# DLRM tower on one core: table lookups by matmul at 512 columns for two groups at once, all ten small tables looked up this way, and each pair of groups' layers put between its grams

**Profiler page.** The page is one execution under the profiler, slowest core; times in us unless marked ns, Lnnn a source line. Parts: engine busy times, 40 slices in busy tenths (PEclk is TensorE's granted clock), DMA queues, the critical chain, the costliest instruction groups (busy, mean ns, idle before and its releaser), DMA issues.

```text
span 382.2 us, 13200 instructions
## 1 busy us (share of the span) xinstructions
PE 335.4 (88%) x6088; PEld 301.5 (79%) x6088; DVE 184.2 (48%) x90; ACT 124.8 (33%) x215; POOL 259.7 (68%) x275
## 2 busy tenths in 40 slices
PE   0788867686799899999799999999999999999995
PEld 0778757676788789889788898889888898888774
DVE  3899990337442297227532497227824396200000
ACT  2343441242223341334233341324222343324211
POOL 4877877777777777777777777777777777760200
PEclk9999995799899999999899999999999999999999
DMA  7766536944422445126421445125432533250400
GB/s 203 174 166 175 147 80 163 283 153 121 117 73 57 156 114 138 51 58 203 132 73 50 157 122 130 57 57 196 109 101 56 190 82 82 92 175 22 161 17 0
DMA packets 31460, 44.86 MB, mean 117 GB/s; under 512 B 17843, under 2 KB 23219, under 8 KB 31406
## 3 DMA queue, kind: packets, MB, share of 16 engines
q1 hardware_dynamic: 22038, 26.32, 22.9%
q0 software_dynamic: 8576, 17.44, 17.2%
q10 hardware_dynamic: 792, 0.26, 0.4%
HBM read 33.50 MB, written 10.49 MB: 115 GB/s over the span
## 4 chain that ended last, share of the span: by engine, by line
PE 56%; POOL 28%; issue 10%; DMA 3%; DVE 2%; ACT 1%; ACTq 0%; DVEq 0%
POOL rows L324 27%; PE look_ps L354 20%; PE mid_ps L392 10%; PE layer_ps L410 10%; PE layer_ps L419 7%; PE mid_ps L366 5%; PE layer_ps L407 3%; DVE match L523 2%; POOL extra L335 2%; DMA rows<-in_table,index 1%; DMA index<-in_index 1%; PE layer_ps L427 1%; ACT hidden L602 0%; ACT hidden L596 0%; ACTq L216 0%
## 5 line engine op out<-in xcount | busy, mean ns | idle before, releaser
L324 POOL DMA_INDIRECT rows<-in_table,index x256 | 248.2, 970 | 81.8 <-issue 75.0
L523 DVE TENSOR_TENSOR match<-look_ids,row_number_ps 125x2048 fp32r<-125x2048 int16 x76 | 172.6, 2286 | 141.5 <-PE look_ps L354 135.4
L354 PE MATMUL look_ps<-match,table_high 125*128 125x256 f32 x608 | 159.9, 299 | 19.3 <-DVE table_low L531 17.5
L354 PE MATMUL look_ps<-match,table_low 125*128 125x256 f32 x608 | 153.7, 289 | 0.0
L354 PEld LDWEIGHTS look_ps<-match,table_high 125*128 125x128 f32 x608 | 120.7, 198 | 24.0 <-issue 14.3
L354 PEld LDWEIGHTS look_ps<-match,table_low 125*128 125x128 f32 x608 | 120.8, 199 | 0.2 <-issue 0.2
L392 PEld LDWEIGHTS mid_ps<-turned 128*32 128x32 f32 x4096 | 46.3, 111 | 18.1 <-issue 14.5
L392 PE MATMUL mid_ps<-turned 128*32 128x27 f32 x4096 | 55.5, 197 | 4.9 <-ACT turned L580 1.5
L366 PE MATMUL mid_ps<-identity,rows 128*128 128x128 f32 x256 | 42.1, 289 | 16.6 <-DMA rows<-in_table,index 14.0
L565 ACT COPY turned<-look_ps 128x512 f32<-128x512 f32 (+1 forms) x40 | 31.8, 795 | 71.7 <-PE look_ps L354 71.7
L576 ACT COPY turned<-mid_ps 128x512 f32<-128x512 f32 x64 | 42.7, 673 | 26.2 <-PE mid_ps L366 25.8
(11 more groups left out here) (25 smaller groups left out, 52.1 us busy)
## 6 DMA issues: line engine op xcount, KB each, us to landing
scratch<-grams SPq DMA_DIRECT2D x8, 864.0 KB, 3.8
look_ids<-in_look_rows SPq DMA_DIRECT2D x40, 128.0 KB
rows<-in_table,index POOLq DMA_INDIRECT x256
scratch<-grams SPq DMA_DIRECT2D x8, 416.0 KB, 5.1
pairs<-scratch SPq DMA_DIRECT2D x88, 29.2 KB
grams<-in_table SPq DMA_DIRECT2D x4, 448.0 KB
pairs<-in_table SPq DMA_DIRECT2D x3, 448.0 KB
hidden<-in_table SPq DMA_DIRECT2D x3, 448.0 KB
```

The costliest lines, as they stand in the source:

```text
L324: pool.indirect_dma_start(out=rows[j % 2][:, at, :], out_offset=None, in_=tables[GATHERED[at]], in_offset=bass.IndirectOffsetOnAxis(ap=ind ...
L354: last = nc.tensor.matmul(look_ps[pair % 2][:, r % 2, :], part[0:table_rows, r, c, :], match[number % 2][0:table_rows, c, :], start=(c == ...
L523: nc.vector.tensor_tensor(match[number % 2][0:table_rows], look_ids[b][0:table_rows, r % 2].unsqueeze(1).broadcast_to(shape), row_number_p ...
```

**Old kernel.**

| what | us |
|---|---|
| time, median of 3 runs (lowest to highest) | 383.45 (383.42 to 385.15) |
| the profiled execution's own time | 384.17 |
| its span | 382.2 |
| TensorE matmuls busy | 335.4 (88%) |
| GpSimd busy | 259.7 (68%) |
| VectorE busy | 184.2 (48%) |
| ScalarE busy | 124.8 (33%) |
| mean granted TensorE clock | 0.973 |
| the first gather starts at | 5.5 |
| longest wait of a turn for gathered rows | 3.1 |

**Task.**

```python
# ids (2048, 26), 26 tables of 1,000 to 125,000 rows x 128, r_dense_features (2048, 128)
e = jnp.stack([tbl_0[ids[:, 0]], ..., tbl_25[ids[:, 25]]], axis=1)           # (2048, 26, 128)
combined = jnp.concatenate([dense_features[:, None, :], sparse_features], axis=1)   # 27 features
interactions = jnp.einsum('bnd,bmd->bnm', combined, combined)
interactions_flat = interactions[:, _TRIU_I, _TRIU_J]                        # 351 pairs
z = jnp.concatenate([dense_features, interactions_flat], axis=1)
h = jnp.concatenate([z, r_dense_features], axis=1)                           # (2048, 607)
h = jnp.maximum(h @ W_top1 + b_top1, 0.0)                                    # 512
h = jnp.maximum(h @ W_top2 + b_top2, 0.0)                                    # 256
y = h @ W_top3                                                               # (2048, 1), float32
```

**Change tried.** Groups 1 and 2, 3 and 4, 5 and 6 are looked together: one unit is one table for both groups, 16 matmuls of 512 columns, whose two matches hold four parts of the table for 512 ids each. Groups 0 and 7 keep looks of 256 columns, two tables to a unit. All ten tables are looked in every group; the gathers of the tenth are gone. ScalarE copies each raw table into PSUM too, and VectorE takes the low part from there. For each pair of groups the looks come in a row with the turns of its first group; after the first group's grams the layers of the group before it and its own run between the turns of the second, and then come the second group's grams. A group's first two gram steps no longer wait for its last turn. The last group's turns have the layers of the group before between them, and only its own layers are left after its grams. ScalarE's order follows TensorE's. The diff is cut; of the orders only the new ones are shown.

```diff
+def look_units(groups):
+
+
+    alone = LOOKS // 2
+    yield from ((0, 0, 2 * q) for q in range(alone))
+    for g in range(1, groups - 1, 2):
+        yield from ((g, g + 1, r) for r in range(LOOKS))
+    yield from ((groups - 1, groups - 1, 2 * q) for q in range(alone))
+
+
...
-            def look(g, r):
-                number, pair = look_number(g, r), pair_number(g, r // 2)
-                if g == 0 or r == LOOKS - 1:
-                    pe.wait_ge(tables_split, r + 1)
-
-                after(pe, looked, pair - 1)
-                pe.wait_ge(match_ready, number + 1)
-                for c in range(PARTS):
-                    for part in (table_high, table_low):
-                        last = nc.tensor.matmul(look_ps[pair % 2][:, r % 2, :], part[0:table_rows, r, c, :],
-                                                match[number % 2][0:table_rows, c, :],
-                                                start=(c == 0 and part is table_high),
-                                                stop=(c == PARTS - 1 and part is table_low))
-                last.then_inc(look_done, 1)
+            def look(u):
+
+
+                one, two, r = units[u]
+                for i in range(2):
+                    if one == 0 and two == 0:
+                        pe.wait_ge(tables_split, r + i + 1)
+                    if i == 0:
+                        after(pe, looked, u - 1)
+                    pe.wait_ge(match_ready, 2 * u + i + 1)
+                    if one == two:
+                        found = match[i][0:table_rows].rearrange("p (c n) -> p c n", n=N)
+                        for c in range(PARTS):
+                            for part in (table_high, table_low):
+                                end = nc.tensor.matmul(look_ps[u % 2][:, i * N:(i + 1) * N], part[0:table_rows, r + i, c, :],
+                                                       found[:, c, :], start=(c == 0 and part is table_high),
+                                                       stop=(c == PARTS - 1 and part is table_low))
+                    else:
+                        found = match[i][0:table_rows].rearrange("p (c n) -> p c n", n=2 * N)
+                        for c in range(HALF):
+                            for part in (table_high, table_low):
+                                end = nc.tensor.matmul(look_ps[u % 2][:], part[0:table_rows, r, i * HALF + c, :],
+                                                       found[:, c, :], start=(i == 0 and c == 0 and part is table_high),
+                                                       stop=(i == 1 and c == HALF - 1 and part is table_low))
+                    end.then_inc(match_used, 1)
             def turn(g, k):
                 j, u = g * TILES + k // UNITS, k % UNITS
@@ -363,221 +332,214 @@
                 after(pe, mid_out, number - 2)
                 pe.wait_ge(gathered[j % 2][u], 16 * UNIT_OF * (j // 2 + 1))
                 for n in range(UNIT_OF):
...
                 if k == 0:
-
-                    pe.wait_ge(mid_out, turn_number(g, TURNS - 1 if g + 1 < groups else UNITS - 1) + 1)
-                    pe.wait_ge(looked, pair_number(g, LOOK_PAIRS - 1) + 1)
+                    pe.wait_ge(mid_out, turn_number(g, UNITS - 1) + 1)
+                    pe.wait_ge(looked, units_until(g))
                     pe.wait_ge(dense_put, g + 1)
-                if k == STEPS // TILES and g + 1 == groups:
+                if k == STEPS // TILES:
...
             pe.wait_ge(identity_made, 1)
+            look(0)
+            turn(0, 0)
+            look(1)
+            turn(0, 1)
+            turn(0, 2)
+            look(2)
+            turn(0, 3)
+            look(3)
+            turn(0, 4)
             turn(0, 5)
+            look(4)
             turn(0, 6)
+            pe.wait_ge(dense_in, 16)
+            gram(0, 0)
+            gram(0, 1)
+            look(pair_unit(1, 0))
             turn(0, 7)
+            gram(0, 2)
+            gram(0, 3)
+            look(pair_unit(1, 1))
+            for g in range(1, last, 2):
+
+                for r in range(2, 9):
+                    look(pair_unit(g, r))
+                    turn(g, r - 2)
+                look(pair_unit(g, 9))
+                gram_steps(g)
+                if g == 1:
                     pe.wait_ge(dense_rest_in, 16)
                     pe.wait_ge(weights_summed, 1)
                     pe.wait_ge(weights_in, WEIGHT_DMAS)
+                layer1(g - 1, 0)
+                turn(g + 1, 0)
+                layer1(g - 1, 1)
+                turn(g + 1, 1)
+                look(next_unit(g, 0))
+                layer2(g - 1)
+                turn(g + 1, 2)
+                turn(g + 1, 3)
+                layer3(g - 1)
+                layer1(g, 0)
+                turn(g + 1, 4)
+                layer1(g, 1)
+                turn(g + 1, 5)
                 layer2(g)
+                look(next_unit(g, 1))
+                turn(g + 1, 6)
                 layer3(g)
+                gram_steps(g + 1)
+            turn(last, 0)
+            look(alone_unit(last, 2))
+            turn(last, 1)
+            look(alone_unit(last, 3))
+            turn(last, 2)
+            look(alone_unit(last, 4))
+            turn(last, 3)
+            layer1(last - 1, 0)
+            turn(last, 4)
+            layer1(last - 1, 1)
+            turn(last, 5)
+            layer2(last - 1)
+            turn(last, 6)
+            layer3(last - 1)
+            gram_steps(last)
+            layer1(last, 0)
+            layer1(last, 1)
+            layer2(last)
+            layer3(last)
...
-            def matches(g, r):
-                number, pair = look_number(g, r), pair_number(g, r // 2)
-                b = pair % ID_SLOTS
-                if r % 2 == 0:
-                    dve.wait_ge(look_ids_in[b], 16 * (pair // ID_SLOTS + 1))
-
-                after(dve, look_done, number - 1)
-                shape = [table_rows, PARTS, N]
+            def matches(u, i):
+                one, two, r = units[u]
+                if i == 0:
+                    dve.wait_ge(look_ids_in[u % ID_SLOTS], 16 * (u // ID_SLOTS + 1))
+
+                after(dve, match_used, 2 * u + i - 1)
+                if one == two:
+                    shape = [table_rows, PARTS, N]
+                    ids = look_ids[u % ID_SLOTS][0:table_rows, i * N:(i + 1) * N]
+                    numbers = row_number_ps[0:table_rows]
+                else:
+                    shape = [table_rows, HALF, 2 * N]
+                    ids = look_ids[u % ID_SLOTS][0:table_rows]
+                    numbers = row_number_ps[0:table_rows, i * HALF:(i + 1) * HALF]
                 nc.vector.tensor_tensor(
-                    match[number % 2][0:table_rows],
-                    look_ids[b][0:table_rows, r % 2].unsqueeze(1).broadcast_to(shape),
-                    row_number_ps[0:table_rows].unsqueeze(2).broadcast_to(shape),
+                    match[i][0:table_rows].rearrange("p (c n) -> p c n", c=shape[1]),
+                    ids.unsqueeze(1).broadcast_to(shape), numbers.unsqueeze(2).broadcast_to(shape),
                     ALU.is_equal).then_inc(match_ready, 1)
             def split_low(r):
-                dve.wait_ge(tables_high, r + 1)
-                nc.vector.tensor_tensor(table_low[0:table_rows, r].rearrange("p c d -> p (c d)"), raw[r % RAWS],
+                dve.wait_ge(raw_copied, r + 1)
+                nc.vector.tensor_tensor(table_low[0:table_rows, r].rearrange("p c d -> p (c d)"), raw_ps,
                                         table_high[0:table_rows, r].bitcast(fp32).rearrange("p c d -> p (c d)"),
                                         ALU.subtract).then_inc(tables_split, 1)
             dve.wait_ge(row_numbers_made, 1)
             nc.vector.tensor_copy(row_number_ps[:], row_number[:]).then_inc(row_numbers_copied, 1)
-            for b in range(2):
-                nc.vector.memset(turned[b][:, N * FEATURES:], 0.0).then_inc(pads_zeroed, 1)
             dve.wait_ge(row_numbers_copied, 1)
-            for r in range(looks_of(0)):
-                matches(0, r)
+            for r in range(LOOKS):
+                matches(r // 2, r % 2)
                 split_low(r)
-                if r < AHEAD:
-                    matches(1, r)
-            split_low(LOOKS - 1)
-            for r in range(AHEAD, looks_of(1)):
-                matches(1, r)
+            for u in range(pair_unit(1, 0), pair_unit(1, 0) + LOOKS):
+                matches(u, 0)
+                matches(u, 1)
             dve.wait_ge(w1_dense_in, 2 * 16)
             nc.vector.tensor_tensor(w1_dense_sum[:], w1_dense_sum[:], w1_dense_second, ALU.add).then_inc(weights_summed, 1)
-            for g in range(2, groups):
-                for r in range(looks_of(g)):
-                    matches(g, r)
+            for u in range(pair_unit(1, 0) + LOOKS, len(units)):
+                matches(u, 0)
+                matches(u, 1)
         @block.scalar
         def _(act):
             def split_high(r):
```

(211 more changed lines are left out.)

261 lines of the change are left out of this document (75 added, 186 removed).

**Predicted.** TensorE, GpSimd's gathers and VectorE's matches were taken as close paces, VectorE setting the wide-look rows. Last grams near 341 us, plus 10 us repacking, 15 us layers and 3 to 5 us clock, gave 370 us; predicted 371 us, range 362 to 381.

**Effect.** Slower: a run takes 17.6% more time than it did.

The changed kernel takes 450.75 us (median; 449.65 to 454.06) against 383.44 us: 1.176 times as long, 95% interval 1.169 to 1.184, or 67.3 us more. The profiled execution spans 447.9 us, and its mean granted TensorE clock is 0.912, against 0.973.

A forecast was written before the change was run, and what follows sets the result against it.

The forecast's parts named there:

- The 8.7 us for four gram steps and a turn: Middle of the kernel: one group's grams and a turn take 8.7 us, counted twice in a pair of groups.
- 371 us: Whole kernel: predicted time, range 362 to 381 us; chance of faster put at 0.84.
- A pair was put at 84 us: Middle: a pair of groups takes about 84 us, against 80.8 us of gathers and about 85 us before.
- the 38 forecast: Row of eight wide looks in a pair: VectorE's matches set that stretch, 38 us.
- The clock was priced at the end only, 3 to 5 us: End of the kernel, last layers: 3 to 5 us lost to a lower clock after the idle time.
- The prediction's own way to the other side, 389 us: Late turns and matches, clock falling at idle stretches: 6 us more per pair, longer opening, 389 us; slower given 0.09.
- Three paces were said to lie close together: Middle: TensorE 42.6 us between groups, GpSimd's gathers 40.4 us per group, VectorE 2.30 us a match.
- 4.7 us a look: Wide looks in a row: two matches need 4.7 us, against TensorE's 4.0 us with a turn.
- 0.217 us: Wide looks: one matmul of 512 columns, an estimate taken from a layer pass; 16 make a 3.5 us look.
- The layers' stretch was put at 29 us: Within a pair: layers, turns and two looks take some 29 us, an estimate.
- Group 0's grams were put near 52 us: Opening: group 0 has its gathers near 48 us and its grams near 52 us.
- 10 forecast: End, after the last group's grams: 10 us for the repacking, before 15 us for the layers.

**Why the prediction was wrong.**

**The main cause: gram steps in a row.** The new order runs a group's four gram steps, 512 small matmuls, with nothing between them but a turn (four 128x128 transposes). TensorE then stops for 0.5 to 2.5 us at a time on nothing that the profile names: 34.4 us in all against 0.9 us before, and one group's grams with their turn take 11.6 to 14.5 us. With its gram steps put in a row and all else left, the kernel before went from 383.5 to 418.6 us. With the steps parted again by layers, and the ids of the matches loaded early, the changed kernel went from 450.75 to 417.8 us; loading the ids early alone gave 4.8 us. So the grams' order, with the clock that it costs, is worth about 28 of the 67 us in the changed kernel, and was enough to make the kernel before 35 us slower.

**What the stops are.** A gram matmul carries its own weight load, so a step is 256 instructions in 1.8 us. The queue that carries TensorE's instructions moved 44 packets, 0.72 MB, in the changed kernel, which has 5664 matmuls and as many loads: 11328 / 44 = 257 instructions to a packet (12176 / 48 = 254 before). The Trainium skill, "Runtime: NRT & Kernel Launch", section "Instruction fetch mechanics", says that instructions are refilled in 16 KiB blocks of 256; the packets agree. The places of the stops say the rest. In the kernel before with its steps in a row, all 23 stops ahead of gram matmuls that nothing releases, 44.3 us, come a multiple of 256 instructions after one another. In the changed kernel 19 of the 24 do, 29.6 of the 34.4 us; of the other 4.8 us, 3.9 are ScalarE's copies of the last wide look. Between 152 and 166 us, where one group's grams run, the queue moved four packets (packets, MB, share of the DMA engines' time):

```profile
q8 instruction: 4, 0.07, 1.9%
```

Their starts lie 3.4 to 4.4 us apart, and nowhere in that kernel less than 3.3 us, while a gram step uses up one block in 1.8 us. So TensorE waits there for its instructions. This is read from the traces alone: no run changed the number of instructions and left the order. The same section of the Trainium skill calls the crossing of a block mostly hidden. Here it is when long matmuls stand between the steps, 0.9 us in all, and it is not when the steps follow each other.

**The 8.7 us for four gram steps and a turn were too few.** That is little more than their busy time (4 x 1.8 us, and 0.55 us for the turn), so the prediction took it that what stands next to them does not matter. The stretches measured 13 us, and two of them make a pair. Six of them and the last group's are some 30 us, enough by itself to turn 371 us into a slower kernel; but it was not the only loss, since with the steps parted the kernel still took 417.8 us.

**Pair by pair.** A pair was put at 84 us. From the last gram of one pair to that of the next, 105.1 and 106.9 us were measured. In the second pair the row of looks took 43.9 us for the 38 forecast, the two blocks of grams 12.5 and 11.9 us for 8.7 each, and the layers between them 33.5 us for 29; waits of 2.1 us ahead of the looks and 1.3 us ahead of the grams came on top.

**The clock was priced at the end only, 3 to 5 us.** Mean granted clock was 0.912 against 0.973. The stretch after a pair's second grams ran at 0.76, the lower of its two levels (1.2 GHz) for part of it, after TensorE had been idle for 5.6 of the 13 us before; single wide looks there took 5.5 to 6.8 us. In the kernel before with grams in a row the clock of the profiled run was 0.894; with the grams parted in the changed kernel it was 0.967, and the same instructions kept TensorE busy for 345.9 in place of 354.3 us. The Trainium skill, "TensorE: Matmul & The Clock Gate", section "Part 1: The HAM clock gate", has the clock follow how busy TensorE has been; the traces agree. The prediction's own way to the other side, 389 us, did name the clock at each idle stretch, but gave it 6 us a pair together with late gathers and late matches, and had no idle time inside the grams.

**Three paces were said to lie close together; in a row of eight wide looks the matches were the right one.** 4.7 us a look was forecast, 38 us for the row; 4.6 us and 36.5 us were measured in the first pair, where the clock was full. With half of every match left unwritten looks came 4.09 us apart, a row took 4 us less and a pair 3.2 us less. It follows that the wide look, whose matmul takes 0.228 us where 0.217 us was put and two narrow ones took 0.24 us, saved next to nothing in the rows: TensorE's 3.65 us in place of 3.84 us hide behind two matches of 2.3 us.

**The layers' stretch was put at 29 us and took 35 us in the first pair.** This was a term mis-sized: four halves of layer 1 at 3.5 us, two of layer 2 at 3.5 us, two wide looks at 3.65 us and seven turns at 0.55 us make 32 us before any wait.

**The hand-overs were left out.** Before, a copy by ScalarE ran behind the next look. Now the first gram waits 1.3 us for the last look's copy, the third about 1 us for the last turn's, and the next pair's looks some 2 us for theirs. With layers moved so that the first two kinds are mostly hidden, the kernel with parted grams went from 417.8 to 411.8 us in one run of each, but 3.7 us of that lie in the opening, which was the same in both, and a pair took 95.4 us for 95.2. So what these waits cost is not shown.

**What held, and what only looks so.** Group 0's grams were put near 52 us, and its first two steps ended at 52.8 us (the other two at 62.9). From the last gram to the last layer 1 there were 10.7 us of waiting (10 forecast). Waits of turns for gathered rows fell from 14.0 to 2.3 us, but they fell to 2.2 us too in the kernel before with its gram steps in a row, which still gathers the tenth table: a slower TensorE is enough for it, and no run shows a gain from the gathers taken away. GpSimd waited 55.1 us for TensorE.

**What stays open.** With grams parted and ids early, 34 us of loss remain. The distance of two pairs, 95.2 us against 85.2 us for two groups before, accounts for 30 of them if the three pairs are alike. In it the matches cost some 3 to 4 us a pair; the rest was not taken apart by a run. In that kernel TensorE also waited 19.1 us for the repacked pairs, 11.4 us of it before the last layers, and it has no such wait in the kernel before.

**What to carry to other kernels.**

Many short matmuls, each with its own weights, want long work between them: their price is not their busy time but depends on what stands around them, so do not gather them into a block. When such a stretch has idle time that nothing releases, count TensorE's instructions from one stop to the next: here it was 256, and the time was that of their supply. Compare the distance of two equal stages, and not the total alone, when a gain of some us rests on single runs. A unit of work that is made wider for TensorE pays only if its feeder keeps up when the units stand in a row. When an order is changed, list for every first use which copy or DMA has to end, and what ran meanwhile before.

**What was not expected of the hardware.**

- TensorE's idle time on no releaser in grams went from 0.9 to 44.3 us by a change of order alone.
- The stops come every 256 instructions, matmuls and weight loads counted together, and not at the borders of steps.
- That order cost busy time too: TensorE's rose from 335.4 to 343.1 us for the same instructions, at a mean clock of 0.894 in place of 0.973.
- A matmul of 512 columns took 0.228 us in a row, one of 256 columns 0.12 us in the kernel before: the pace per column barely fell with the width.
